# S4D long convolution on one core: filter tables made in six parts, mode sums in strips, angles on GpSimd

## What was changed

The filter is now made in six parts of 16, 16, 16, 16, 32 and 32 channels. Part 0 is made in the prologue, the others begin at steps 0, 12, 24, 34 and 60, by two timetables (`SMALL`, `LARGE`). The mode sums write four strips of 32 partitions in turn, in place of one strip per pass, and are spread over 2 or 4 steps. The later parts' angles move from VectorE to GpSimd. The store of a part's rows is at units 6, 13, 20, 29 and 43. In the prologue the mode parameters are turned once for each 64 rows and copied twice by ScalarE; the sixteen channels of part 0 are turned by small transposes of their own; squares, `xz` and the squared half sine are made on ScalarE; the exponential's polynomial is interleaved with the angles; and `W` for the first pair is loaded in four pieces. In each step ScalarE does the split and `zh` before the table work.

```diff
+PARTS = ((0, 16), (16, 16), (32, 16), (48, 16), (64, 32), (96, 32))
+BEGINS = (None, 0, 12, 24, 34, 60)
+STORED = (None, 6, 13, 20, 29, 43)
+SMALL = {"ang": (0, 0, 1), "whole": (1, 1, 2), "frac": (1, 1, 2), "sine": (2, 2, 3), "expo": (2, 2, 3),
+         "mod": (4, 4, 5), "prod": (5, 5, 6), "swap": 6, "a": (6, 7), "b": (7, 7), "sum": (7, 8),
+         "mode": (9, 10), "rows": 11, "scales": 11, "y": 12, "ybc": 13}
+LARGE = {"ang": (0, 1, 2), "whole": (3, 4, 6), "frac": (3, 5, 7), "sine": (4, 6, 8), "expo": (6, 8, 10),
+         "mod": (9, 10, 11), "prod": (12, 13, 14), "swap": 13, "a": (15, 16), "b": (14, 15), "sum": (17, 17),
+         "mode": (18, 19, 20, 21), "rows": 22, "scales": 23, "y": 24, "ybc": 25}
+MODE_PARTS = (1, 2, 2, 2, 4, 4)
...
@@ sync
             def store_rows(c):
...
-                for a in range(2):
-                    sp.dma_start(v_dram.ap()[CH * c:CH * c + CH, a]...,
-                                 v16[CH * a:CH * a + CH, :, :]...).then_inc(g_vout, 16)
+                for q in range(STRIPS):
+                    ch = first + n // 2 * (q % 2)
+                    sp.dma_start(v_dram.ap()[ch:ch + n // 2, q // 2]...,
+                                 v16[32 * q:32 * q + n // 2, :, :]...).then_inc(g_vout, 16)
...
-            sp.dma_start(W[:, 0, 0:8, :], w_rows(0, 0, 8)).then_inc(w_first, 16)
+            for a in range(2):
+                for i in range(2):
+                    sp.dma_start(W[:, 0, 4 * i + 2 * a:4 * i + 2 * a + 2, :], w_rows(0, 4 * i + 2 * a, 4 * i + 2 * a + 2)
+                                 ).then_inc(w_first[a], 16)
             sp.dma_start(W[:, 0, 8:16, :], w_rows(0, 8, 16)).then_inc(w_loaded[0], 16)
+            sp.wait_ge(w_loaded[0], 16)
             load_w(1)
...
-                if U % (TURN // 2) == 12 and U // (TURN // 2) + 1 < NCHUNK:
-                    store_rows(U // (TURN // 2) + 1)
+                if U in STORED:
+                    store_rows(STORED.index(U))
                 if U % 2 == 0 and U and U // 2 + 1 < G:
                     sp.wait_ge(s2_done, 4 * U)
...
                     load_w(U // 2 + 1)
@@ gpsimd
+            def angles(c, i):
+                pool.wait_ge(g_tab, 3 * c)
+                of, by = angle_operands(c, i)
+                tt(table(ang, c, i), of, by, ALU.mult).then_inc(g_ang, 1)
@@ scalar, each step
                 split(j + SPLIT_LEAD)
-                if j // TURN + 1 < NCHUNK:
-                    tables(j // TURN + 1, j % TURN)
                 z_hi(j + 1)
+                if j == 0:
+                    root(1)
...
+                tables(j)
@@ tensor
-            def mode_sums(c, a):
+            def mode_sums(c, k):
+                half = PARTS[c][1] // 2
+                each = half // MODE_PARTS[c]
...
-                for h in range(CH):
-                    ins = pe.matmul(gen_ps[32 * a:32 * a + 32, 2 * HIGH * h:2 * HIGH * h + 2 * HIGH],
-                                    osc[:, HIGH:, a, h], g_a[:, :, :, a, h], start=True, stop=True)
+                for h in range(each * k, each * k + each):
+                    for q in range(STRIPS):
+                        hh = half * (q % 2) + h
+                        ins = pe.matmul(gen_ps[32 * q:32 * q + 32, 2 * HIGH * h:2 * HIGH * h + 2 * HIGH],
+                                        low[:, :, q // 2, hh], g_of(g_a, c)[:, :, :, q // 2, hh], start=True, stop=True)
@@ tensor, prologue
+            for r in range(6):
+                ins = turn_first(r)          # 16 channels, [16, 64] each
+            ins.then_inc(s_first, 1)
...
+            for r in range(6, 14):
+                ins = turn_first(r)
+            ins.then_inc(s_first, 1)
+            exchange(0)
+            mode_sums(0, 0)
             for r in range(8):
-                ins = pe.transpose(p_kturn[:, r // 4, 128 * (r % 4):128 * (r % 4) + 128],
-                                   srcs[:, 6 + r].rearrange("p a n -> p (a n)"), ident[:, :])
+                ins = turn(p_kturn[:, r // 4, 128 * (r % 4):128 * (r % 4) + 128], 6 + r)
             ins.then_inc(s_kturn, 1)
-            exchange(0)
-            keep_clock_up(2)
-            mode_sums(0, 0)
-            mode_sums(0, 1)
             y_factor(0)
-            pe.wait_ge(g_vhi, 2)
-            keep_clock_up(4)
-            mean_sum(1)
-            dev_sum(1)
-            first_product(0)
+            pe.wait_ge(s_turned, 4)
+            keep_clock_up(3)
+            first_product(0)
+            mean_sum(1)
@@ vector, prologue (the polynomial's steps between the tables' operations)
-            exp_parts(xz[:, :], em[:, :], w2, (w0, w1))
...
+            horner(em[:, :], w1, 5040.0)
+            angles(0)
+            horner_ready()
+            horner(em[:, :], w1, 720.0)
+            angles(1)
...
```

More of the change, by code:

```diff
@@ L89, in conv_block @@
         steps = sb("steps", [P, ENT + HIGH])
[L93 to L102, removed]
+        ang = sb("ang", [P, ENT * 2 * MOST])
+        osc = sb("osc", [P, ENT * 2 * MOST])
+        g_a = sb("g_a", [P, 2 * HIGH * 2 * MOST])
+        g_b = sb("g_b", [P, 2 * HIGH * 2 * MOST])
+        krow = sb("krow", [P, 2 * HIGH, LOW])
+        v16 = sb("v16", [P, 2, 2 * L], F16)
+        l1 = sb("l1", [P, 1])
+        rl1 = sb("rl1", [P, 1])
+        l1_diag = sb("l1_diag", [P, P])
+        y_half = sb("y_half", [P, MOST])
         u_sb = sb("u_sb", [P, 4, 4, 2, P])
@@ L111, in conv_block @@
         gen = ExitStack()
-        srcs = sb("srcs", [P, 14, 2, N], where=gen)
+        srcs = sb("srcs", [P, 14, N], where=gen)
         a_in = sb("a_in", [P, 4 * N + 2], where=gen)
@@ L124, in conv_block @@
         sinh = sb("sinh", [P, 2 * N], where=gen)
+        sinh2 = sb("sinh2", [P, 2 * N], where=gen)
         wk = sb("wk", [P, 3, 2 * N], where=gen)
@@ L133, in conv_block @@
         ldt = a_in[:, 4 * N:4 * N + 2]
+        xz = srcs[:, 4:6, :].rearrange("p a n -> p (a n)")
         genp = ExitStack()
[L136 to L137 removed]
+        p_turn = pb("p_turn", [N, 2, 512], where=genp)
+        p_kturn = pb("p_kturn", [N, 2, 512], where=genp)
         genp.close()
         z_ps = pb("z_ps", [P, 2, 2, 512])
+        genq = ExitStack()
+        p_first = pb("p_first", [N, 14, 16], where=genq)
+        genq.close()
         y_ps = pb("y_ps", [P, 2, 512])
@@ L216, in dev_count, with table, flat, high @@
             return 2 * gg + 2 if gg < 2 else gg + 4
[L218 to L230, removed]
+        def table(buf, c, i):
+            n, (lo, hi) = PARTS[c][1], PIECES[i]
+            return buf[:, lo * 2 * n:hi * 2 * n].rearrange("p (e a h) -> p e a h", a=2, h=n)
+        def flat(buf, c, i):
+            n, (lo, hi) = PARTS[c][1], PIECES[i]
+            return buf[:, lo * 2 * n:hi * 2 * n]
+        def high(c):
+            return table(osc, c, 0)
+        def of_part(rows, c, e):
+            first, n = PARTS[c]
+            return turned[:, rows, first:first + n].unsqueeze(1).to_broadcast([P, e, 2, n])
+        def per_entry(cols, c):
+            return steps[:, cols].unsqueeze(2).unsqueeze(3).to_broadcast([P, cols.stop - cols.start, 2, PARTS[c][1]])
         def angle_operands(c, i):
@@ L234, in angle_operands, with g_of, swapped, modes_before @@
             rows = slice(2, 4) if i == 0 else slice(0, 2)
-            return of_chunk(rows, c, hi - lo), per_entry(slice(0, HIGH) if i == 0 else slice(lo - HIGH, hi - HIGH))
+            return of_part(rows, c, hi - lo), per_entry(slice(0, HIGH) if i == 0 else slice(lo - HIGH, hi - HIGH), c)
         def exponent_operands(c, i):
             lo, hi = PIECES[i]
-            return of_chunk(slice(4, 6), c, hi - lo), per_entry(
-                slice(LOW, LOW + HIGH) if i == 0 else slice(lo - HIGH, hi - HIGH))
+            return of_part(slice(4, 6), c, hi - lo), per_entry(
+                slice(LOW, LOW + HIGH) if i == 0 else slice(lo - HIGH, hi - HIGH), c)
         def factor(c, kind, k):
             r = 6 + 4 * kind + 2 * k
[L245 to L251, removed]
+            return of_part(slice(r, r + 2), c, HIGH)
+        def g_of(buf, c):
+            n = PARTS[c][1]
+            return buf[:, 0:2 * HIGH * 2 * n].rearrange("p (k e a h) -> p k e a h", k=2, e=HIGH, a=2)
+        def swapped(c):
+            n = PARTS[c][1]
+            return gen_ps[:, 0:HIGH * 2 * n].rearrange("p (e a h) -> p e a h", e=HIGH, a=2)
+        def modes_before(c):
+            return sum(MODE_PARTS[:c])
+        def timetable(j):
+            for c in range(1, len(PARTS)):
+                at = SMALL if PARTS[c][1] == 16 else LARGE
+                if 0 <= j - BEGINS[c] <= at["ybc"]:
+                    yield c, at, j - BEGINS[c]
+        mode_rows = gen_ps[:, :].rearrange("p (h m) -> p m h", m=2 * HIGH)
         @block.sync
@@ L294, in _ @@
                                  ).then_inc(stored[(U - 1) % 4], 16)
-                if U % (TURN // 2) == 12 and U // (TURN // 2) + 1 < NCHUNK:
-                    store_rows(U // (TURN // 2) + 1)
+                if U in STORED:
+                    store_rows(STORED.index(U))
```

(212 more changed lines are left out.)

210 lines of the change are left out of this document (99 added, 111 removed).

## What the kernel has to compute

```python
# x: (2, 128, 256, 256) float32; per channel two filters from 64 complex modes (one for each image axis)
def _ssm_kernel(A_re, A_im, C_re, C_im, log_dt, L):
    A = A_re + 1j * A_im
    C = C_re + 1j * C_im
    dt = jnp.exp(log_dt)
    dtA = dt[:, None] * A
    K = C * (jnp.exp(dtA) - 1.0) / A
    vand = jnp.exp(dtA[:, :, None] * jnp.arange(L, dtype=dtA.real.dtype))
    return 2.0 * jnp.einsum('chn,hnl->chl', K, vand).real       # (2, H, L)
k1 = _bidir_pad(_ssm_kernel(A_re0, ..., 256), 256)   # forward and flipped backward filter, axis 1
k2 = _bidir_pad(_ssm_kernel(A_re1, ..., 256), 256)   # the same for axis 2
u = _gn(x)                                           # group norm, 32 groups of 4 channels
u_f = jnp.fft.rfftn(u, s=(512, 512), axes=(-2, -1))
k_f = jnp.einsum('chm,chn->chmn', jnp.fft.fft(k1, n=512), jnp.fft.rfft(k2, n=512))
y = jnp.fft.irfftn(jnp.einsum('bhmn,chmn->bchmn', u_f, k_f), s=(512, 512))[..., :256, :256]
y = y + jnp.einsum('bhxy,ch->bchxy', u, D)
return x + y
```

## Where the time went without the edit

| | before |
|---|---|
| time, median of 3 | 826.68 us |
| the profiled execution: its own time / its span | 832.32 us / 830.5 us |
| busy PE, VectorE, ScalarE, GpSimd | 756.6, 591.3, 520.9, 593.3 us |
| mean granted TensorE clock | 0.96 |
| PE: two products, all matmul groups L622 and L638 | 4096 of 275 to 278 ns each (pipelined), x1024 and x2048 groups |
| PE: mode sums L658, 512 matmul records | 34.4 us busy |
| VectorE in one pair: 2 x L741, 2 x L758, 2 x L771 (mean 678, 685, 742 ns) | 4.2 us |
| GpSimd in one pair: L387 (2164 ns) and 2 x L391 (819 ns) | 3.8 us |
| stretch 80 to 230 us: PE / VectorE / GpSimd busy, granted clock | 144.6 / 110.7 / 121.5 of 150 us, 0.95 |
| stretch 230 to 265 us: the same | 28.9 / 20.3 / 19.8 of 35 us, 0.90 |
| stretch 635 to 780 us: the same | 145.0 / 103.5 / 110.1 of 145 us, 1.00 |

### Profiler output for the unedited kernel

One profiled execution on the slowest core, in us unless ns is written; L12 is line 12 of the kernel. 1 busy time (PEld: TensorE's weight loads), 2 busy tenths in 40 slices (PEclk: granted clock), 3 DMA queues, 4 the chain that ended last, 5 costly groups with the idle time before them and its releaser, 6 DMA issues.

```text
span 830.5 us, 17185 instructions
## 1 busy us (share of the span) xinstructions
PE 756.6 (91%) x6768; PEld 654.2 (79%) x6768; DVE 591.3 (71%) x1018; ACT 520.9 (63%) x664; POOL 593.3 (71%) x724
## 2 busy tenths in 40 slices
PE   0379999999979999999979999999997999999997
PEld 0258888888858888888758888888885888888886
DVE  8969977785647997677275897778574777776554
ACT  5536677863536667976335667886363666666661
POOL 3066888897537889899545788889763777778780
PEclk9959999998989999999799999999998999999999
DMA  9225777775187777777338777777518777764443
GB/s 324 102 79 173 219 240 217 241 234 184 52 255 241 240 243 249 226 237 250 103 104 288 216 245 242 244 235 243 175 58 277 237 249 250 248 198 145 146 145 142
DMA packets 134560, 170.13 MB, mean 205 GB/s; under 512 B 2768, under 2 KB 68560, under 8 KB 134480
## 3 DMA queue, kind: packets, MB, share of 16 engines
q1 hardware_dynamic: 134480, 169.03, 64.4%
HBM read 101.39 MB, written 67.63 MB: 204 GB/s over the span
## 4 chain that ended last, share of the span: by engine, by line
PE 60%; DVE 13%; POOL 13%; issue 6%; ACT 5%; DMA 2%; SPq 0%; POOLq 0%; ACTq 0%; DVEq 0%
PE y_ps L638 27%; PE z_ps L622 27%; POOL xl L387 5%; PE gen_ps L658 4%; POOL t_sb L391 4%; DVE t_sb L771 3%; DVE zl L758 2%; ACT zh L537 2%; DMA W<-v_rows 2%; DVE bst L741 2%; POOL g_a L333 2%; POOL osc L333 1%; PE y_ps L645 1%; ACT u_sb L522 1%; DVE osc L787 1%
## 5 line engine op out<-in xcount | busy, mean ns | idle before, releaser
L622 PE MATMUL z_ps<-W,xh 128*128 128x256 f16 x2048 | 351.2, 276 | 18.5 <-DMA W<-v_rows 18.5
L638 PE MATMUL y_ps<-W,zh 128*128 128x256 f16 x2048 | 355.8, 278 | 10.0 <-DVE t_sb L771 10.0
L387 POOL TENSOR_TENSOR xl<-u_sb,xh 128x1024 f16<-128x1024 f32 x128 | 277.0, 2164 | 52.7 <-ACT xh L529 52.7
L758 DVE SCALAR_TENSOR_TENSOR zl<-z_ps,zh 128x512 f16<-128x512 f32 x256 | 164.7, 685 | 180.1 <-ACT zh L537 179.9
L638 PE MATMUL y_ps<-W,zl 128*128 128x256 f16 x1024 | 282.1, 276 | 0.0
L622 PE MATMUL z_ps<-W,xl 128*128 128x256 f16 x1024 | 282.0, 275 | 0.0
L537 ACT ACTIVATE zh<-z_ps 128x1024 f16<-128x1024 f32 x128 | 130.2, 1017 | 175.5 <-PE z_ps L622 175.3
L622 PEld LDWEIGHTS z_ps<-W,xh 128*128 128x128 f16 x2048 | 201.1, 99 | 46.7 <-DMA W<-v_rows 19.4
L638 PEld LDWEIGHTS y_ps<-W,zh 128*128 128x128 f16 x2048 | 199.0, 98 | 45.3 <-DVE zl L758 11.8
L771 DVE SCALAR_TENSOR_TENSOR t_sb<-y_ps,y_bc,t_sb 128x512 f32<-128x512 f32 x256 | 180.6, 742 | 38.8 <-PE y_ps L638 38.5
L391 POOL TENSOR_SCALAR t_sb<-x_sb,t_coef 128x512 f32<-128x512 f32 x256 | 207.0, 819 | 0.0
(11 more groups left out here) (131 smaller groups left out, 341.0 us busy)
## 6 DMA issues: line engine op xcount, KB each, us to landing
x_sb<-in_x SPq DMA_DIRECT2D x64, 1024.0 KB, 5.5
out<-t_sb SPq DMA_DIRECT2D x63, 1024.0 KB, 5.6
W<-v_rows SPq DMA_DIRECT2D x31, 1032.0 KB, 8.7
W<-v_rows SPq DMA_DIRECT2D x2, 516.0 KB, 4.8
out<-t_sb SPq DMA_DIRECT2D x2, 512.0 KB, 2.8
v_rows<-v SPq DMA_DIRECT2D x8, 64.0 KB, 1.7
c_in<-in_coefs SPq DMA_DIRECT2D x1, 256.0 KB, 2.7
a_in<-in_params SPq DMA_DIRECT2D x1, 129.0 KB, 2.3
```

What stands on the lines that cost most here:

```text
L387: pool.tensor_tensor(xl[:, n % 4], u_sb[:, n % 4], xh[:, n % 4], ALU.subtract).then_inc(xl_done, 1)
L622: ins = pe.matmul(z_ps[:, n % 2, i, L * t:L * t + L], u[:, n % 4, 2 * i + s, t, :], W[:, g % 2, row + half, s:s + L], start=n_mm == 0, sto ...
L638: ins = pe.matmul(y_ps[:, i, L * s:L * s + L], z[:, n % 2, 2 * i + t, s, :], W[:, w, row + half, t:t + L], start=n_mm == 0, stop=n_mm == 5)
L758: ins = dve.scalar_tensor_tensor(zl[:, k, :, s, :], z_v[:, :, 1 - s, ::-1], Z_SCALE, zh[:, k, :, s, :], ALU.mult, ALU.subtract)
```

## Measured

Change in run time: -3.7%.

The kernel after takes 797.66 us (median of 4 runs, 797.0 to 800.04), the kernel before 827.29 us in the same session (826.2 to 833.62): a ratio of 0.963, 95% interval 0.958 to 0.968, about 30 us less. The profiled execution after took 797.81 us, with a span of 795.8 us. The one before took 832.32 us, 5 us over its median, so the differences between the two traces add up to 34.7 us of span and not to 30.

The account below looks back on a forecast made before the run. TensorE was taken to set the end, with 128 product pairs at about 680 us. The terms summed as 826.7 - 13 - 28 + 4 + 8 - 5 = 793 us; predicted was 791 us, between 774 and 807.

Parts of the forecast that it names:

- 3 us net of other losses: Steps: about 8 us lost to three rows-and-scales steps and fuller GpSimd steps, less 5 us from ScalarE's new order.
- Waits for W: SyncE queue: late W and slow products behind it, three times, all expected back because stores follow their rows: 28 us gain.
- Prologue: Before the first product: sixteen channels halve tables and mode sums, reordering helps, VectorE's statistics still stand: 13 us gain.
- Mode sums: Between products: 112 channels summed, not 96, clock costs cancelling and no overlap between strips: 4 us more.
- The overlap: Mode sums: if the strips overlap, the time nears 778 us; the forecast sum assumed no overlap.
- Losses by the fuller steps: Steps: three with a small part's rows and scales, and fuller GpSimd steps, cost about 8 us.
- The step with rows and scales together: VectorE: rows and scales of a small part in one step, about 4.6 us on top of its 4.2 us.
- What ScalarE's order gives: ScalarE in each step: the new order was to give back 5 us.
- The way to a slower kernel that was named: First 60 steps: each of fourteen sums halves the clock beyond a product, VectorE and GpSimd stall: near 835 us; slower 0.04.

## Review

### Why the prediction was right, and where it was wrong

The time, forecast at 791 us between 774 and 807 us, came out at 797.66 us. The direction and the size were right, but two terms of the sum were wrong on the side of the gain and one on the side of the loss, and they nearly cancelled: forecast were 13 and 28 us of gain, 4 us of cost for the mode sums and 3 us net of other losses; found were 20, 25 and 15 us of gain and some 30 us of loss. That the number came within 7 us is therefore luck in part. (The forecast's own sum gives 793 us; for the step to 791 us it has no reason.)

The main cause of the measured gain is in three parts: the prologue is 20 us shorter, the matrices W arrive in time (25 us), and the mode sums overlap in alternating strips (15 us). About 30 us of these 60 us are lost again, for the most part to waits that the new timetable makes. The 60 us are a rough sum, since the three parts were measured against different kernels: 2 of the 15 us lie in the prologue and are counted twice, and some 5 us that shorter runs of the mode sums save behind the first product (26.1 us in place of 20.7 us in one strip after another) are not in it.

- Waits for W, forecast at 28 us: right. With nothing changed in the kernel before but the place of the store, so that the queue of transfers no longer stood at rows that were not made, the time fell from 828.7 to 803.8 us, 25 us. The three waits of 6 us and the products at the lower clock behind them both went, 18.5 and 9.4 us in the traces.
- Prologue, forecast at 13 us because VectorE's statistics still stood ahead of the first zl: the term was too small. The first product starts 19.9 us earlier (43.34 us instead of 63.23 us), and the statistics hardly held it up: they had moved forward too, and the first zl began at 47.94 us, 0.7 us after the end of the first zh. The mode sums are 7.2 us of the 19.9 us; how the rest divides among the prologue's changes no run separates. An earlier start counts in full: with twelve idle matmuls more ahead of the first product it started 9.3 us later and the span grew by 9.2 us. But right behind it time is lost. The first eight pairs take 54.8 us where they took 41.3 us, so at the ninth pair the kernel after is only 6.3 us ahead; that belongs to the losses below.
- Mode sums, forecast to cost 4 us more, with no overlap between strips and the clock's cost the same: this step failed. Behind the first product the sums take 9.6 us of TensorE instead of 26.1 us, and in the prologue 1.15 us instead of 8.30 us. With the strips written one after another, and the same matmuls otherwise, the sums took 23.9 us in place of 10.7 us in all and the kernel 812.9 us, 15 us more. The overlap was named as what would bring 778 us; it came, but what it gave was spent elsewhere. The Trainium skill, TensorEngine Tiling (Array Packing), Tiling Modes, says that different tiles can load weights and multiply in parallel; the traces agree, 32 records in 0.65 us alternating and in 1.37 us in runs.
- Losses by the fuller steps, forecast at 8 us less 5 us that ScalarE's new order gives back: this step failed too, it was too small and at the wrong place. The step with rows and scales together was to be the expensive one. It costs VectorE 3.4 us twice and 4.8 us once, near the 4.6 us forecast, but TensorE waits for nothing behind the first two (124 and 201 us) and 0.7 us behind the third (277 us). What ScalarE's order gives was not tried by itself. The loss lies elsewhere. First, the exchange and the sums stand one step behind the GpSimd work that feeds them: TensorE waited 17.6 us there instead of 3.4 us, and with both moved one step later the kernel took 776.1 us, 22 us less. Second, the angles on GpSimd come behind the group's coefficients and a split, and VectorE's whole turns, which wait for them, stand ahead of zl and the results in VectorE's order: with the angles back on VectorE the kernel took 782.4 us, 15 us less. A third, small part is the second group's coefficients, which the new order hangs behind the first results: with the old order there, the kernel took 793.4 us, 4 us less, at the edge of the noise.

These three losses are not simply additive: singly they are 22, 15 and 4 us, 41 us in all, where 60 us of gain and a measured 30 us leave 30 us as a remainder. No run had two of them undone together, so how they overlap is open. Of the gains, the one for W was measured singly in the kernel before and the one of the alternation in the kernel after; the prologue's 20 us are read from the traces and from the delay of 9.3 us.

The way to a slower kernel that was named, each of the fourteen short sums halving the clock for longer than a product, did not come: the product behind a short sum took 2.75 us at 113 us and 2.77 us at 119 us; a few were slow, as the one of 4.40 us at 188 us, where TensorE had waited for GpSimd just before.

### What to carry to other kernels

In an engine's fixed order, a consumer that stands one step behind its producer has no margin when the producer's step begins with other work; one step more of distance moved only 2.5 us of waiting elsewhere here and gave 22 us in all. Before work is moved to the engine that is less busy, look at what must wait for it and at what stands behind that waiter in its own queue: the few microseconds of angles that left VectorE were dear, because the results of a pair stood behind the wait for them. And a queue that issues transfers in order must not be given a wait for data that is made two steps later.

### What the runs showed of the hardware

Matmul records of 32 columns and 16 moving elements in float32 cost 65 to 68 ns each when 64 of them in a row write the same 32 partitions (8.30 us for 128, 4.34 us for 64), 43 to 50 ns in runs of 8 or 16 (1.37 us for 32, 3.20 us for 64, and 1.54 us for 32 in a 32-channel part, at 380.34 us), and 18 to 22 ns when each matmul, two records, writes another strip than the one before (1.15 us for 62, 0.65 us for 32, 0.71 us for 32 in a 32-channel part).

That a run of 8 is cheaper than one of 64 comes from the changes of strip, by the starts of the records in the trace with the strips one after another. Inside a strip the starts lie 57 ns apart in the 16-channel parts and 65 ns in the 32-channel ones. At each change of strip seven steps together take 0.20 to 0.22 us and not 0.40 to 0.46 us: the last records of one strip and the first of the next run together. For the 32 records at 380.34 us, 31 steps of 65 ns, less 0.23 us at each of three changes, and 0.22 us for the last record, make 1.55 us. The 64 records of the kernel before had 63 steps of 65 ns and no change: 4.1 us and 0.2 us. The clock made no difference to them: 64 records took 4.34 us at 199.56 us with a mean granted clock of 0.63, and 4.36 us at 604.41 us with 1.00. Why the starts lie 57 ns apart in the smaller parts was not tried.

VectorE's whole turns, one tensor-scalar operation on float32, take 0.48 us for 128x512 in the prologue (at 17.38 and 17.97 us), where GpSimd is idle, and on the average 1.56 us in the kernel after (ten of them, those of the prologue included). GpSimd and VectorE in the order of time:

```profile
60.80 3.38 DVE L848 TENSOR_SCALAR osc<-ang,phase 128x256 f32<-128x256 f32 x2 [5.08 <-POOL ang L378]
...
61.72 2.18 POOL L431 TENSOR_TENSOR xl<-u_sb,xh 128x1024 f16<-128x1024 f32 x1
...
63.89 1.71 POOL L435 TENSOR_SCALAR t_sb<-x_sb,t_coef 128x512 f32<-128x512 f32 x1
64.11 1.01 DVE L853 SCALAR_TENSOR_TENSOR osc<-osc,ang 128x256 f32<-128x256 f32 x2
```

The first row joins two whole turns and shows the form of the first; the second, 128x512, lasts from 61.84 to 64.18 us: it ends 0.28 us after GpSimd's 2.18 us operation that began just before it. The Trainium skill, SBUF — State Buffer, Who interferes with whom, says that a tensor-scalar operation of VectorE can use a pair of ports that it shares with GpSimd, and that whoever issues first keeps the pair for a whole instruction while the other is blocked. The trace agrees with that here: 2.34 us beside GpSimd, 0.48 us without it. With the angles on VectorE the same forms take 0.77 us on the average:

```profile
L851 DVE TENSOR_SCALAR osc<-ang,phase 128x512 f32<-128x512 f32 x10 | 7.7, 767 | 0.0
```

So moving the angles cost twice. VectorE waited for them three times, 9.8 us in all, once in each of the first three later parts; and each time the next whole turn then began just as GpSimd went on with its next split, and took 2.34 or 2.35 us (61.84, 138.97 and 215.54 us). How the 15 us divide between the two no run separates.
